# Setup of a 32-image convolution, attention and expert kernel: loads on two queues, order of the first statistics, place of the activation table load

## The edit

The constants are loaded on two queues: image 0, the convolution weights, the expert biases, the bias rows and the expert weights on SyncE's, the other eight on ScalarE's, with `gmat` first. There are four semaphores in place of one, and each engine waits for what it uses, where it uses it first: TensorE for `gmat` at its start, for the split weights ahead of a convolution, for the expert weights ahead of an expert product and for the seven other constants ahead of the first transposes (all of these in the unrolled iterations only). VectorE does the split of the weights behind iteration -3 in place of ahead of all iterations, so that image 0's statistics precede it. ScalarE does an Exp on one column ahead of its first wait, and no longer waits for the split.

```diff
+STATS_AHEAD = 3
-def iterations(eng, images, run):
+def iterations(eng, images, run, then=None):
...
         run(Iteration(0, i, images))
+        if then and i == -STATS_AHEAD:
+            then()
...
-        CONST_LOADS = 12
+        CONST_LOADS, WEIGHT_LOADS = 7, 3
...
-            loads = [(ident[:], identity), (gmat[:], group_mean), (ids[:], expert_ids), (rows24[:], bias_rows),
-                     (cb[:], conv_b), (lnw[:], ln_w), (lnb[:], ln_b), (rb[:], router_b),
-                     (es[0:3 * E, T - 1, 0:C], expert_b), (rw[:], router_w), (es_flat[:, 0:TAPS * C], conv_w),
-                     (ew[:], expert_w.rearrange("d (e c) -> d e c", e=E))]
+            weights = [(es_flat[:, 0:TAPS * C], conv_w), (es[0:3 * E, T - 1, 0:C], expert_b), (rows24[:], bias_rows)]
 
             sp.dma_start(xc[0][:], x[0]).then_inc(s_loaded[0], 16)
-            for dst, src in loads:
-                sp.dma_start(dst, src).then_inc(s_const, 16)
+            for dst, src in weights:
+                sp.dma_start(dst, src).then_inc(s_weights, 16)
+            sp.dma_start(ew[:], expert_w.rearrange("d (e c) -> d e c", e=E)).then_inc(s_ew, 16)
...
         def _(pe):
-            pe.wait_ge(s_const, 16 * CONST_LOADS)
-            pe.wait_ge(s_wsplit, WSPLIT)
+            pe.wait_ge(s_gmat, 16)
...
                         if n == 0:
+                            if it.static:
+                                pe.wait_ge(s_wsplit, WSPLIT)
...
                     pe.wait_ge(s_zg, E * g.n + e + 1)
+                    if it.static:
+                        pe.wait_ge(s_ew, 16)
...
                 def misc_x1(g, h):
                     nonlocal reader
+                    if it.static:
+                        pe.wait_ge(s_const, 16 * CONST_LOADS)
...
         def _(act):
+            A = nc.scalar
+            loads = [(ident[:], identity), (cb[:], conv_b), (lnb[:], ln_b), (lnw[:], ln_w), (rw[:], router_w),
+                     (ids[:], expert_ids), (rb[:], router_b)]
+            A.dma_start(gmat[:], group_mean).then_inc(s_gmat, 16)
+            for dst, src in loads:
+                A.dma_start(dst, src).then_inc(s_const, 16)
+            act.wait_ge(s_nhalf, 1)
+            A.activation(ge[:, 0:1], nhalf[:], ACT.Exp)
             act.wait_ge(s_gnpad, 2)
-            act.wait_ge(s_wsplit, WSPLIT)
-            A = nc.scalar
...
-            dve.wait_ge(s_const, 16 * CONST_LOADS)
-            cw = es_flat[:, 0:TAPS * C]
...
+            def split_weights():
+                dve.wait_ge(s_weights, 16 * WEIGHT_LOADS)
+                es_flat = es[:].rearrange("p t n -> p (t n)")
+                cw = es_flat[:, 0:TAPS * C]
...
+                dve.wait_ge(s_const, 16 * CONST_LOADS)
...
-            iterations(dve, NB, run)
+            iterations(dve, NB, run, split_weights)
```

More of the change, by code:

```diff
@@ L186, in build @@
         s_const = sem("s_const")
+        s_gmat = sem("s_gmat")
+        s_weights = sem("s_weights")
+        s_ew = sem("s_ew")
         s_wsplit = sem("s_wsplit")
@@ L824, in _ @@
             V = nc.vector
-            es_flat = es[:].rearrange("p t n -> p (t n)")
-            dve.wait_ge(s_const, 16 * CONST_LOADS)
-            cw = es_flat[:, 0:TAPS * C]
[L829 to L840, removed]
+            def split_weights():
+                dve.wait_ge(s_weights, 16 * WEIGHT_LOADS)
+                es_flat = es[:].rearrange("p t n -> p (t n)")
+                cw = es_flat[:, 0:TAPS * C]
+                eb, eblo, ebt = (es[0:3 * E, T - 1, i * C:(i + 1) * C] for i in range(3))
+                cwh, cwl = (ap[:].rearrange("p a b -> p (a b)") for ap in (cwhi, cwlo))
+                V.tensor_copy(cwh, cw).then_inc(s_wsplit, 1)
+                V.tensor_copy(ebhi[:], eb).then_inc(s_wsplit, 1)
+                dve.wait_ge(s_wsplit, 2)
+                V.tensor_tensor(cwl, cw, cwh.bitcast(F32), ALU.subtract).then_inc(s_wsplit, 1)
+                V.tensor_tensor(eblo, eb, ebhi[:].bitcast(F32), ALU.subtract).then_inc(s_wsplit, 1)
+                dve.wait_ge(s_wsplit, 4)
+                V.tensor_scalar(ebt, eblo, rows24[:, 1:2], None, ALU.mult).then_inc(s_wsplit, 1)
+                dve.wait_ge(s_wsplit, 5)
+                V.scalar_tensor_tensor(out=ebs[:], in0=ebhi[:].bitcast(F32), scalar=rows24[:, 0:1], in1=ebt,
+                                       op0=ALU.mult, op1=ALU.add).then_inc(s_wsplit, 3)
+                dve.wait_ge(s_const, 16 * CONST_LOADS)
             def run(it):
```

## The program it belongs to

```python
x = x + _L0_conv_ref(_gn(x), L0_conv_weight, L0_conv_bias)
t = _to_tokens(x)                       # 1024 tokens of 128 channels per image
t = t + _L1_attn_ref(_ln_t(t), L1_attn_ln_weight, L1_attn_ln_bias)
t = t + _L1_ffn_ref(_ln_t(t), L1_ffn_router_w, L1_ffn_router_b, L1_ffn_expert_w, L1_ffn_expert_b)
x = _from_tokens(t, x)
# attention: xn = x/|x|; sim = xn @ xn.T / 0.5; sim = softmax(sim, -1); sim += softmax(sim, -2);
#            y = x - 0.1 * sim @ x; layer norm of y
# ffn: softmax router over 8 experts, the two largest, renormalised; weighted sum of their outputs
```

## The kernel as it stood

| | |
|---|---|
| time, median of 3 runs | 2109.62 us (2108.24 to 2113.11) |
| the profiled execution's own time | 2111.65 us |
| its span | 2109.5 us |
| mean granted TensorE clock | 0.977 |
| busy, share of the span | TensorE 95%, VectorE 82%, ScalarE 53%, GpSimd 19% |

### Its profile

One profiled execution on the slowest core, in us unless ns is written; L12 is line 12 of the kernel. 1 busy time (PEld: TensorE's weight loads), 2 busy tenths in 40 slices (PEclk: granted clock), 3 DMA queues, 4 the chain that ended last, 5 costly groups with the idle time before them and its releaser, 6 DMA issues. The chain is left out here.

```text
span 2109.5 us, 35088 instructions
## 1 busy us (share of the span) xinstructions
PE 1996.2 (95%) x10624; PEld 1517.7 (72%) x10624; DVE 1722.2 (82%) x5062; ACT 1121.4 (53%) x2305; POOL 398.1 (19%) x327
## 2 busy tenths in 40 slices
PE   3688999999999999999999999999999999999877
PEld 2577777777777777777777777777777777777543
DVE  2267888888889888889888888988888898888874
ACT  1456565555555555555655556565555556555430
POOL 1112212222120222212021212212121211222110
PEclk9799999999999999999999999999999999999988
DMA  1000222222322122222211232222122222212234
GB/s 58 11 11 11 81 81 71 69 93 101 101 91 84 67 68 92 100 101 90 80 71 64 96 100 100 91 80 72 61 100 100 93 91 83 76 52 90 91 112 169
DMA packets 52837, 171.59 MB, mean 81 GB/s; under 512 B 6608, under 2 KB 7144, under 8 KB 52712
## 3 DMA queue, kind: packets, MB, share of 16 engines
q1 hardware_dynamic: 52712, 170.30, 23.8%
HBM read 152.45 MB, written 17.83 MB: 81 GB/s over the span
## 5 line engine op out<-in xcount | busy, mean ns | idle before, releaser
L413 PEld LDWEIGHTS ps_att<-u,s 128*128 128x128 f32 x4096 | 489.9, 193 | 36.6 <-issue 25.6
L413 PE MATMUL ps_att<-u,s 128*128 128x128 f32 x4096 | 507.0, 277 | 1.5 <-DVE s L939 1.5
L422 PE MATMUL ps_ffn<-zg,ew 128*128 128x512 f32 x1024 | 494.6, 607 | 9.0 <-DVE zg L1028 8.9
L609 ACT ACTIVATE es<-ps_sim 128x1024 f32<-128x1024 f32 x256 | 261.4, 1021 | 303.0 <-PE ps_sim L391 302.8
L1028 DVE TENSOR_TENSOR zg<-zT,gb 128x1024 f32<-128x1024 f32 x256 | 309.3, 1219 | 84.9 <-DMA gb<-gate_rows 64.8
L615 ACT ACTIVATE fx<-s 128x1024 f32<-128x1024 f32 x256 | 269.1, 1052 | 136.6 <-DVE s L932 134.6
L932 DVE TENSOR_TENSOR s<-es,rbc 128x1024 f32<-128x1024 f32 x256 | 311.4, 1228 | 34.0 <-ACT rbc L621 31.8
L939 DVE SCALAR_TENSOR_TENSOR s<-fx,ci,s 128x1024 f32<-128x1024 f32 x256 | 328.9, 1285 | 9.1
L422 PEld LDWEIGHTS ps_ffn<-zg,ew 128*128 128x128 f32 x1024 | 183.1, 194 | 147.5 <-issue 129.8
L401 PE MATMUL ps_conv<-gnhi,cwhi 128*128 128x512 f32 x576 | 255.9, 444 | 6.8 <-DVE gnlo L891 5.7
L401 PE MATMUL ps_conv<-gnlo,cwhi 128*128 128x512 f32 x576 | 235.2, 408 | 0.0
(11 more groups left out here) (103 smaller groups left out, 2619.3 us busy)
## 6 DMA issues: line engine op xcount, KB each, us to landing
gb<-gate_rows SPq DMA_DIRECT2D x256, 512.0 KB, 3.8
xc<-x SPq DMA_DIRECT2D x32, 512.0 KB, 4.7
out<-outc SPq DMA_DIRECT2D x64, 256.0 KB, 4.8
gate_rows<-grow SPq DMA_DIRECT2D x32, 32.0 KB
es<-conv_w SPq DMA_DIRECT2D x1, 576.0 KB
ew<-expert_w SPq DMA_DIRECT2D x1, 512.0 KB
ident<-identity SPq DMA_DIRECT2D x1, 64.0 KB
gmat<-group_mean SPq DMA_DIRECT2D x1, 64.0 KB
```

The lines of the kernel that those rows point to most:

```text
L413: m = mm(tile(ps_att, t), tile(s1[k % RING], t), u[g.par][:, k, :], start=(k == 0 and t % TPH == 0), stop=(k == T - 1), skip_group_check=True)
L422: m = mm(half(ps_ffn, h), ew[:, e, :], half(zg[e % ZG_RING], h), start=(e == 0), stop=(e == E - 1), skip_group_check=True)
L609: A.activation(es[:, t, :], ps_sim[:], ACT.Exp, scale=INV_TEMP, accum_out=rsum[g.par][:, t:t + 1]).then_inc(s_e_tile, 1)
```

## Forecast, written ahead of the run

The prediction took the first 24 us as one unoverlapped chain from the loads to image 0's first convolution; about 6.1 us from the earlier copy plus 1.28 us of table load give 7.4 us, hence 2102.5 us, between 2098.5 and 2107.0.

## On the chip

New time over old: 0.9967, so close to no change.

| | before | after |
|---|---|---|
| time, median | 2111.36 us (9 runs, 2108.24 to 2113.11) | 2103.94 us (9 runs, 2101.34 to 2106.58) |
| ratio, after to before | | 0.9967, 95% interval 0.9957 to 0.9978 |
| the profiled execution's own time | 2111.65 us | 2101.4 us |
| its span | 2109.5 us | 2099.5 us |
| busy time of TensorE, VectorE, ScalarE | 1996.2, 1722.2, 1121.4 us | 1993.6, 1722.6, 1121.4 us |

The kernel became faster: by 7.4 us between the medians, by 7.0 us from the ratio (0.0033 of 2111.36 us; the interval gives 4.6 to 9.1). The median of the kernel before, taken beside it, stands 1.7 us above the one known ahead of the result.

The account below looks back on a forecast made before the run.

Parts of the forecast that it names:

- The landing of the weights: In the setup, image 0, convolution weights and biases (1.13 MB) land in an estimated 5.5 to 7.0 us, allowed 7.5.
- The copy of the mean: On image 0's setup chain, the group mean's copy comes near 10.9 instead of 16.99 us, gaining about 6.1 us.
- The table load: ScalarE's table load ahead of image 0's rounding, 1.28 us, moves under the loads and leaves the chain.
- the wrong releaser: In the setup, the end of the weight split, near 10.7 us, was to release the copy of the group mean.
- That the shift arrives whole: Later prologue steps follow from image 0, so the 7.4 us shift reaches the end almost whole, less a little for bandwidth.
- The way to the other side: Shifted prologue work meets one more low stretch of TensorE's clock, costing up to some 8 us: about 2110.5 us.

## Review

### Why the prediction was right

The time was forecast at 2102.5 us, between 2098.5 and 2107.0, and is 2103.94 us; a gain of 7.4 us was summed up from the rows of before, and 7.4 us lie between the medians (7.0 by the ratio, 4.6 to 9.1).

**The main cause.** The chain from the first loads to image 0's first convolution, on which nothing overlaps, became 7.26 us shorter (the convolution starts at 16.71 instead of 23.97 us), and its length arrives whole at the end. Three terms make it up. The split of the weights starts 4.18 us earlier (11.48 to 7.30), because it waits for its own three loads, issued right behind the image, and no longer for all twelve constants. Statistics and group mean no longer stand between the split and the copy of the mean: 2.36 us less, of which 0.59 are given back in front of the copy, so 1.77 net. The rest of the way to the convolution became 1.31 us shorter, and the table load that left it takes 1.28. With the new loads alone the kernel took 2109.16 us, 3.6 below before, and its chain was 3.71 us shorter; with the order of the statistics and the early table load alone it took 2108.82 us, 4.4 below, and 4.16 us of chain. So neither part is the change by itself. The loop over image pairs took no part: the group scale on GpSimd, a step of each image's group norm, starts 9.4 us earlier than before at image 9 and 9.8 us at the last image.

**The terms, one by one.** The landing of the weights was estimated at 5.5 to 7.0 us from the bytes and the 207 GB/s of the first 11.4 us, and put at 7.5 with an allowance for the shared transfer engines; it was 7.30. That the allowance fits so closely is in part luck, since with all loads on one queue the same weights were there by 5.97. The copy of the mean was forecast at 10.9 us and came at 11.04. The table load was to give 1.28 us; the chain gave 1.31. The Trainium skill, page ScalarE: Activation LUTs, section What ACT_TABLE_LOAD costs, states some 1283 ns for the load itself, which agrees with the 1.28 us of the rows, and a drain of some 1380 ns with each change of table; in this chain no such drain shows.

**One step named the wrong releaser.** The prediction had the end of the split release the copy of the mean. In fact VectorE then waited 0.52 us more, for the last small constant on ScalarE's queue. That the sum did not suffer is luck: the weights landed 0.20 us earlier than assumed, which made up for part of it. It also allowed 0.5 us for queues that share the transfer engines; the price of the second queue turned out larger. With all loads on one queue, in the order of need, the split started at 5.97 us without a wait, the copy came at 9.13 and the convolution at 14.77 us, 1.94 us earlier than with two queues, for a time of 2102.46 us. The second queue is thus no source of the gain. It lets the expert weights and the next image travel beside small constants that are awaited, and these beside the weights; which of the two costs how much no run separates. The Trainium skill, page DMA: Bandwidth & Descriptors, section Issuing engines are not separate DMA queues, says that transfers run on the same 16 engines and interleave, whoever starts them. The traces agree with it: the router bias took 2.0 us from issue to landing on one queue, and 6.8 with two.

**That the shift arrives whole** was assumed, and was the step most in doubt: with a delay of 15 us put into the chain the kernel took only 2109.11 us, 3.8 below before. But the instructions for the delay had also moved VectorE's loop in its program, and its turn became cheaper. With the same instructions on one column in place of 1024 the kernel took 2093.61 us. Between the traces of those two, which have the same instructions, 13.18 us of chain became 13.1 us at the last image's group scale. Three other kernels had the same low stretch of the clock in their traces as the kernel before, and say the same: with the new loads alone, the new order and table load alone, and all loads on one queue, the chain was 3.71, 4.16 and 9.20 us shorter, and the last image's group scale came 3.17, 3.40 and 8.99 us earlier. The assumption held, to within 0.8 us.

**The way to the other side** was TensorE's clock, priced at up to 8 us for one more low stretch. The mechanism is there, but between the two profiled executions it worked for the change: after a stretch with TensorE nearly idle the granted clock was at 0.50 (1.2 of 2.4 GHz) for 13.7 us with the change and for 23.9 us before it. The price was mis-sized. The row it was read from has 7.92 us busy in 10 us at half the clock; if the same work takes half the time at the full clock, an estimate from that row is some 4 us. Measured is less: from image 1's to image 2's group scale it is 47.3 to 47.7 us in the four traces with the short stretch and 49.5 to 50.2 us in the four with the long one, so 10.2 us more of the low clock cost about 2.5 us. That accounts for most of what lies between the ends of the two profiled executions (10.0 us) and the chain (7.26).

### What to carry to other kernels

Where a prologue is one chain of waits and all later work follows from it, its length can be worth its full microseconds at the end, as in this kernel of 2.1 ms: write down what each step waits for, give each wait only the loads that it uses, and issue the loads in the order of need, with what is needed late behind what is needed soon, rather than on another queue beside it. Take the gain from the chain in the two traces and not from two spans, where the clock alone moved some 2.5 us here. And when an experiment adds instructions ahead of a loop, check the loop's own period before reading its time.

### What the runs showed of the hardware

**The turn of a loop had a price that instructions ahead of the loop changed.** In the kernel before, VectorE's first operation of each pass waited 1.2 us for its issue, 13.3 us over eleven passes, and the changed kernel does the same (12.6 us). With twelve small additions and their waits ahead of the loop this fell to 2.5 us, and the kernel took 2093.61 us: the additions make the setup chain 1.5 us longer (18.21 against 16.71 us), and still the span of its profiled execution is 8.5 us below the changed kernel's (2091.0 against 2099.5), about what 10.1 less at the turns and 1.5 more in the chain give. It is not the delay that does it: with the same additions on 1024 columns, 13.18 us longer, the waits came to 2.8 us, and a single added operation of 7.61 us left them at 11.9. The distance from one image to the next shows the same, with 61.4 in place of 62.4 us across the turn and 60.9 within a pair in both.

The Trainium skill, page Runtime: NRT & Kernel Launch, section Instruction fetch mechanics, says that a taken branch whose target has left the fetched window has to wait for a fetch. That would fit a wait that moves with the program's place; no run here looks at the fetches themselves, and at which places the wait vanishes was not tried.

**The low stretch of the clock comes in two lengths.** The first one that the clock's record shows in the prologue lasted 13.7 us in four traces and 23.9 us in four others, each time behind a stretch with TensorE nearly idle. The kernel of before, both halves of the change and the kernel with one queue had the long one, the changed kernel and the three with added instructions the short one. With one trace of each kernel the traces leave open whether the length goes with the edit or changes from one execution to the next. The mean granted clock of every execution speaks for the second: it is 0.976 to 0.978 in the four traces with the long stretch and 0.979 to 0.980 in the four with the short one; of 25 executions of the kernel before, 18 have 0.976 and four 0.979, and the nine of the changed kernel range from 0.976 to 0.979. So both lengths seem to occur in one and the same kernel; it is not shown, as those executions have no trace.
